# Cross-attention on eight cores: query operands loaded and rounded first, a warm-up tile, later token keys, bias on VectorE

**Profile.** The page is one execution under the profiler, slowest core; times in us unless marked ns, Lnnn a source line. Parts: engine busy times, 40 slices in busy tenths (PEclk is TensorE's granted clock), DMA queues, the critical chain, the costliest instruction groups (busy, mean ns, idle before and its releaser), DMA issues.

```text
span 145.4 us, 2991 instructions; the slowest of 8 cores (141.0 to 145.4 us)
## 1 busy us (share of the span) xinstructions
PE 129.1 (89%) x1102; PEld 116.8 (80%) x1102; DVE 67.7 (47%) x120; ACT 54.4 (37%) x134; POOL 37.8 (26%) x40
## 2 busy tenths in 40 slices
PE   0069999999997999999999979999999999399992
PEld 0057898899997999999999947667779999299991
DVE  0073153134194871976697994543020568603031
ACT  0373060010095152084547749998472330010000
POOL 7300400003008100010904969940000006900000
PEclk9999999999999999999999999999999999869999
DMA  3999999999236500660000000000000391000422
GB/s 92 227 312 292 339 320 328 350 303 351 118 91 220 237 0 7 211 239 0 5 0 0 0 0 5 2 5 2 5 0 5 87 334 32 0 5 0 180 90 90
DMA packets 4558, 17.75 MB, mean 122 GB/s; under 512 B 862, under 2 KB 1374, under 8 KB 3776
## 3 DMA queue, kind: packets, MB, share of 16 engines
q1 hardware_dynamic: 4544, 17.56, 36.9%
HBM read 16.25 MB, written 1.31 MB: 121 GB/s over the span
## 4 chain that ended last, share of the span: by engine, by line
PE 80%; DVE 7%; issue 4%; ACT 3%; DMA 3%; SPq 0%; DVEq 0%; ACTq 0%
PE PS L679 15%; PE PS L733 12%; PE PS L914 10%; PE PS L871 6%; PE PS L863 5%; PE PS L762 4%; PE PS L815 4%; PE PS L850 4%; PE PS L667 3%; DMA wq_f<-in_wq 3%; PE PS L825 3%; PE PS L796 3%; PE PS L701 2%; PE PS L781 2%; DVE p2s L631 2%
## 5 line engine op out<-in xcount | busy, mean ns | idle before, releaser
L529 DVE TENSOR_REDUCE mpart<-PS 98x4 f32<-98x1024 f32 x16 | 18.7, 1212 | 1.2 <-PE PS L762 1.2
L733 PEld LDWEIGHTS PS<-fold,xT 128*128 128x128 f32 x160 | 18.5, 192 | 0.1
L733 PE MATMUL PS<-fold,xT 128*128 128x56 f32 (+1 forms) x160 | 18.6, 272 | 0.0
L679 PE MATMUL PS<-x_hi,wq_hi 128*128 128x512 f32 x25 | 9.8, 479 | 8.7 <-ACT wq_hi L357 8.7
L416 ACT ACTIVATE e<-PS 128x784 f32<-128x784 f32 x16 | 13.2, 830 | 3.0 <-PE PS L850 2.8
L400 ACT ACTIVATE ex<-PS,neg 128x124 f32<-128x124 f32 x32 | 11.2, 366 | 6.4 <-DVE neg L536 6.4
L914 PE MATMUL PS<-wo_hi,oT_hi 128*128 128x320 f32 x40 | 13.1, 327 | 0.0
L914 PE MATMUL PS<-wo_lo,oT_hi 128*128 128x320 f32 x40 | 13.0, 325 | 0.0
L914 PE MATMUL PS<-wo_hi,oT_lo 128*128 128x320 f32 x40 | 12.9, 322 | 0.0
L679 PEld LDWEIGHTS PS<-x_hi,wq_hi 128*128 128x128 f32 x25 | 5.2, 216 | 9.4 <-issue 8.7
L352 POOL TENSOR_TENSOR xres<-xres,bias 128x640 f32<-128x640 f32 x4 | 6.1, 1555 | 25.4 <-DMA bias<-in_bias 25.4
(11 more groups left out here) (113 smaller groups left out, 263.1 us busy)
## 6 DMA issues: line engine op xcount, KB each, us to landing
xT<-in_xt SPq DMA_DIRECT2D x3, 1280.0 KB, 22.1
wq_f<-in_wq SPq DMA_DIRECT2D x5, 320.0 KB, 7.3
wqT<-in_wqT SPq DMA_DIRECT2D x1, 1600.0 KB, 14.3
wo_f<-in_wout SPq DMA_DIRECT2D x1, 1600.0 KB, 6.9
xT<-in_xt SPq DMA_DIRECT2D x5, 256.0 KB, 6.2
xres<-in_xres SPq DMA_DIRECT2D x1, 1280.0 KB, 5.6
wkca<-in_wkca SPq DMA_DIRECT2D x1, 960.0 KB, 10.2
wk<-in_wk SPq DMA_DIRECT2D x1, 960.0 KB, 16.7
```

The source lines that it names most:

```text
L529: nc.vector.tensor_reduce(mpart[:, d % 2 * R:(d % 2 + 1) * R, d // 2], banks(2 * (d % 2))[0:NQ].rearrange("p (h n) -> p h n", h=R), AX.X, ...
L679: last = mul(PS[:, m, :], w[:, k, m * P:(m + 1) * P], xx[:, k, :], start=(k == 0 and n == 0), stop=(k == KT - 1 and n == 2))
L733: last = mul(PS[:, 6 + g % 2, c0:c0 + len(hs) * GW], xT[:, n, j, at:at + P], fold[:, PIECE_AT[j, hs[0]]:PIECE_AT[j, hs[-1]] + 1, :].rearra ...
```

**Timings so far.**

| | before |
|---|---|
| device time, median of 2 | 148.99 us (148.54 to 149.44) |
| profiled execution | 146.91 us, span 145.4 us on core 6, the slowest |
| spans of the eight cores | 141.0 to 145.4 us |
| TensorE matmul busy | 129.1 us (89%), 1102 instructions |
| VectorE, ScalarE, GpSimd busy | 67.7, 54.4, 37.8 us |
| share of the chain that ended last | TensorE 80%, VectorE 7%, issue 4%, ScalarE 3%, DMA 3% |

**Task.**

```python
query = x @ Wq                                   # (2, 2048, 640) @ (640, 640)
hs = mha(query, enc @ Wk, enc @ Wv)              # 8 heads of 80; enc: 124 context rows
ca_q1 = einsum('btc,th->bch', ca, Wq_ca)         # ca: the last 4 context rows ("tokens")
ca_q1 = ca_q1[:, linspace(0, 383, 2048), :]
ca_hs1 = mha(ca_q1, x, x)                        # keys and values: x itself
ca_hs2 = mha(ca_hs1 @ Wq, ca @ Wk_ca, ca @ Wv_ca)
out = (hs + ca_hs2) @ Wout + b_out + x
```

**Modification.**

- Slices of x and Wq get a semaphore each and are all issued ahead of other loads. The small loads (ctxT, masks, ident, caq, wcaT) move from SyncE's queue to ScalarE's, between its roundings; sel moves behind all of x.
- VectorE makes x_hi, ScalarE only wq_hi. ScalarE first runs an Exp of one element.
- VectorE fills a 128x512 tile with ones, and TensorE multiplies it with itself 12 times before the queries.
- `last_key` moves from slice 2 to slice 3; `key_part(0)` and `key_part(1)` move behind the first and second product of slice 4, the second into bank 7.
- VectorE makes the fifth key piece after `fold`.
- The four additions of the bias to xres move from GpSimd to VectorE, behind p2s.

```diff
+            act.wait_ge(one_made, 1)
+            nc.scalar.activation(spare[:, :], one[:, :], ACT.Exp)
             for k in range(KT):
-                act.wait_ge(xq_in[k], 32)
-                copy(x_hi[:, k, :], xT[:, 0, k, :]).then_inc(xwh_made, 1)
-                copy(wq_hi[:, k, :], wq_f[:, k, :]).then_inc(xwh_made, 1)
+                act.wait_ge(wq_s[k], 16)
+                copy(wq_hi[:, k, :], wq_f[:, k, :]).then_inc(wh_made, 1)
+                if k == 0:
+                    act.dma_start(ctxT[:, :, :], ctxT_in).then_inc(wkca_s, 16)
...
+            nc.vector.memset(warm[:, :].bitcast(F32), 1.0).then_inc(warm_made, 1)
             for k in range(KT):
-                dve.wait_ge(xwh_made, 2 * k + 1)
+                dve.wait_ge(xq_in[k], 16)
+                nc.vector.tensor_copy(x_hi[:, k, :], xT[:, 0, k, :]).then_inc(xh_made, 1)
+                dve.wait_ge(xh_made, k + 1)
                 tt(x_lo[:, k, :], xT[:, 0, k, :], x_hi[:, k, :].bitcast(F32), sub).then_inc(xwl_made, 1)
...
-            pool.wait_ge(xres_s, 32)
-            for i in range(RT):
-                nc.gpsimd.tensor_tensor(xres[:, i, :], xres[:, i, :], bias[:, :], ALU.add).then_inc(xb_made, 1)
...
             tt(p2s[:, 1, :], p2[:, :], p2s[:, 0, :].bitcast(F32), sub).then_inc(p2l_made, 1)
+            dve.wait_ge(xres_s, 32)
+            for i in range(RT):
+                tt(xres[:, i, :], xres[:, i, :], bias[:, :], ALU.add).then_inc(xb_made, 1)
...
-                    if k == 2:
+                    if k == 3:
                         last_key(at // CT, at % CT)
...
+            pe.wait_ge(warm_made, 1)
+            for n in range(12):
+                mul(PS[:, 7, :], warm[:, 0:P], warm[:, :], start=True, stop=True)
             for k in range(KT):
                 if k == 4:
                     pe.wait_ge(small_in, SMALL)
                     pe.wait_ge(as_made, 1)
                     tokens_T(7).then_inc(aTm_ps, 1)
-                    key_part(0)
                 for n in range(3):
                     queries(k, n)
-                    if k == 4 and n == 0:
-                        key_part(1)
+                    if k == 4 and n < 2:
+                        key_part(n)
```

More of the change, by code:

```diff
@@ L65 @@
 LATE.update({2 * RT + 1 + n: ("w", n) for n in range(4)})
-UNIT_BANK = {("k", 0): 5, ("k", 1): 5, ("v", 0): 6, ("v", 1): 7, ("u", 0): 5}
+UNIT_BANK = {("k", 0): 5, ("k", 1): 7, ("v", 0): 6, ("v", 1): 7, ("u", 0): 5}
 UNIT_BANK.update({("b", n): bank for n, bank in enumerate((5, 5, 5, 5, 5, 6, 7, 5))})
@@ L122, in build @@
         one = sb("one", [P, 1])
+        spare = sb("spare", [P, 1])
+        warm = sb("warm", [P, CHUNK], F32R)
         vs_hi = sb("vs_hi", [NK, STRIP], F32R)
@@ L214, in build @@
         xq_in = [sem(f"xq_in{k}") for k in range(KT)]
+        wq_s = [sem(f"wq_in{k}") for k in range(KT)]
         small_in, wkca_s, wqT_s, sel_s = sem("small_in"), sem("wkca_in"), sem("wqT_in"), sem("sel_in")
@@ L218, in build @@
         stored = [sem("stored0"), sem("stored1")]
-        xwh_made, xwl_made, a_ps, qh_made, ql_made = sem("xwh_made"), sem("xwl_made"), sem("a_ps"), sem("qh_made"), sem("ql_made")
+        xh_made, wh_made, warm_made = sem("xh_made"), sem("wh_made"), sem("warm_made")
+        xwl_made, a_ps, qh_made, ql_made = sem("xwl_made"), sem("a_ps"), sem("qh_made"), sem("ql_made")
         k_made, v_made, y_made, strip_zero, one_made = (sem("k_made"), sem("v_made"), sem("y_made"), sem("strip_zero"),
@@ L251, in _ @@
                 sp.dma_start(xT[:, 0, k, :], xt_in[0, :, k, :]).then_inc(xq_in[k], 16)
-                sp.dma_start(wq_f[:, k, :], wq_in[k]).then_inc(xq_in[k], 16)
-                if k == 2:
[L254 to L257, removed]
+                sp.dma_start(wq_f[:, k, :], wq_in[k]).then_inc(wq_s[k], 16)
+            sp.dma_start(wkca[:, :, :], wkca_in).then_inc(wkca_s, 16)
             sp.dma_start(wqT[:, :, :], wqT_in).then_inc(wqT_s, 16)
@@ L260, in _ @@
             sp.dma_start(xT[:, 1], xt_in[1]).then_inc(xc_in[1], 16)
-            sp.dma_start(sel_f[:, :], sel_in).then_inc(sel_s, 16)
             for n in range(2, CHUNKS):
                 sp.dma_start(xT[:, n], xt_in[n]).then_inc(xc_in[n], 16)
+            sp.dma_start(sel_f[:, :], sel_in).then_inc(sel_s, 16)
             sp.wait_ge(a_ps, KT)
@@ L357, in copy @@
                 return nc.scalar.activation(to, of, ACT.Copy)
+            act.wait_ge(one_made, 1)
+            nc.scalar.activation(spare[:, :], one[:, :], ACT.Exp)
             for k in range(KT):
-                act.wait_ge(xq_in[k], 32)
-                copy(x_hi[:, k, :], xT[:, 0, k, :]).then_inc(xwh_made, 1)
-                copy(wq_hi[:, k, :], wq_f[:, k, :]).then_inc(xwh_made, 1)
+                act.wait_ge(wq_s[k], 16)
+                copy(wq_hi[:, k, :], wq_f[:, k, :]).then_inc(wh_made, 1)
+                if k == 0:
+                    act.dma_start(ctxT[:, :, :], ctxT_in).then_inc(wkca_s, 16)
+                if k == 1:
+                    act.dma_start(masks[:, :], masks_in).then_inc(small_in, 16)
+                    act.dma_start(ident[:, :], ident_in).then_inc(small_in, 16)
+                if k == 2:
+                    act.dma_start(caq[:, :], caq_in).then_inc(small_in, 16)
+                    act.dma_start(wcaT[:, :, :], wcaT_in).then_inc(small_in, 16)
             def key_part(n):
@@ L461, in _ @@
             tokens = caq[:, :].unsqueeze(1).unsqueeze(1).broadcast_to([NQ, NH, 2, NT])
+            nc.vector.memset(warm[:, :].bitcast(F32), 1.0).then_inc(warm_made, 1)
             for k in range(KT):
-                dve.wait_ge(xwh_made, 2 * k + 1)
+                dve.wait_ge(xq_in[k], 16)
+                nc.vector.tensor_copy(x_hi[:, k, :], xT[:, 0, k, :]).then_inc(xh_made, 1)
+                dve.wait_ge(xh_made, k + 1)
                 tt(x_lo[:, k, :], xT[:, 0, k, :], x_hi[:, k, :].bitcast(F32), sub).then_inc(xwl_made, 1)
-                dve.wait_ge(xwh_made, 2 * k + 2)
+                dve.wait_ge(wh_made, k + 1)
                 tt(wq_lo[:, k, :], wq_f[:, k, :], wq_hi[:, k, :].bitcast(F32), sub).then_inc(xwl_made, 1)
-                if k == 2:
+                if k == 3:
                     dve.wait_ge(small_in, SMALL)
@@ L490, in _, with key_pieces @@
             set_rows(aTm, 7, aTm_made)
-            for j in range(KT):
+            def key_pieces(j):
                 hs = heads_of(j)
@@ L497, in _ @@
                    head_scale[:, j, hs[0]:hs[-1] + 1].unsqueeze(2).broadcast_to([P, len(hs), NK]), mult).then_inc(kf_made, 1)
+            for j in range(4):
+                key_pieces(j)
             dve.wait_ge(fold_ps, 1)
@@ L504, in _ @@
                    head_one[:, j, hs[0]:hs[-1] + 1].unsqueeze(2).broadcast_to([P, len(hs), YW]), mult).then_inc(fold_made, 1)
+            key_pieces(4)
             for m in range(KT):
@@ L674, in queries @@
                 if n == 0:
-                    pe.wait_ge(xwh_made, 2 * k + 2)
+                    pe.wait_ge(xh_made, k + 1)
+                    pe.wait_ge(wh_made, k + 1)
                 else:
@@ L695, in key_part @@
             def key_part(n):
-                pe.wait_ge(*((ckd_made, 1), (k_made, 1))[n])
+                pe.wait_ge(*((ckd_made, 1), (aTm_made, SETS))[n])
                 pe.wait_ge(wk_s, 16)
@@ L722, in folded @@
                 if g == 1:
-                    pe.wait_ge(aTm_made, SETS)
+                    pe.wait_ge(k_made, 2)
                 if n and g % 2 == 0:
```

**After the run.** Change in run time: +4.6%.

The changed kernel takes 155.33 us (median of 11 runs) against 148.53 us for the kernel before (median of 10): a ratio of 1.046, 95% interval 1.0423 to 1.0496. It is slower by 4.6%, where 4% faster was forecast.

The account below looks back on a forecast made before the run. TensorE was taken to bound the kernel from its first matmul at 8.70 us. Core 6 would lose 3.3 + 3.9 = 7.2 us, but with core 5 slowest, 5.9 us came off the metric: 143.1 us, range 140.6 to 145.6 us.

Parts of the forecast that it names:

- That real work can start at about 6.8 us: Kernel start: table load ahead of the data and x rounding on VectorE let TensorE start 1.9 us sooner.
- That twelve warm-up multiplications put the slow stretch into the wait, for 2.4 us less: Kernel start: twelve slow-pace matmuls fill about 5 us of waiting, so the first fifteen real ones run faster, 2.4 us less.
- That the later loads take only about 1 us back: Slice 4 needs ckb straight after the token keys, and wqT and wk some 4 us sooner: about 1 us back.
- A rival that was named: Waits through slice 4 halve TensorE's pace again, additions delay results until the end: about 148 us; no chance of its own.
- The end: Kernel tail: bias additions on VectorE behind p2s remove a 2.45 us wait and 1.4 us of slow matmuls on core 6.
- The sum: Slowest core's total: core 5, full clock, only 1.3 us of wait at the tail, would end near 139.5 to 140 us.

**Why the prediction was wrong.**

**The main cause.** The change puts two loads of the token keys behind everything that TensorE doesn't need yet, and TensorE, which starts earlier, runs into them. On the slowest core the weights of the token keys, wkca (960 KB), now behind all ten slices of x and Wq, were there at 20.8 us, while TensorE needed them at 17.5 us. wcaT (10 KB), one of the small tiles, moved to ScalarE's queue and issued at 11.93 us, took 19.1 us to land. Standing still at wkca, TensorE lost its clock: 0.50, the level of 1.2 GHz, from about 22 to 45 us on the slowest core. With the same late loads, but the waits filled with multiplications, the granted clock stayed at 0.998 or more on all cores and the kernel took 151.24 us instead of 155.33 us. With wkca and the small tiles back in their old places and the short waits left over filled, it took 145.18 us (on another chip; a ratio of 0.9836 to the kernel before). Up to the first multiplication with xT the kernel lost 11.4 us (52.3 us instead of 40.9 us). Of these, 5.3 us are the half clock from the fold on (17.5 us where the filled kernel took 12.2 us); the other 6.1 us are the start of the fold of Wq with the token keys at 34.8 us instead of 28.7 us (31.4 us less the 2.7 us of key products that no longer precede it).

**That real work can start at about 6.8 us: right, and undersized.** It started at 6.13 us instead of 8.70 us. The early table load and the split of the roundings do what was said.

**That twelve warm-up multiplications put the slow stretch into the wait, for 2.4 us less: right as a mechanism, worth nothing here.** The first fifteen matmuls came 0.23 us apart, where they had come 0.39 us apart before. But with the twelve multiplications taken out again the kernel took 155.32 us against 155.33 us. The time gained was waited away at the loads. The Trainium skill ("TensorE: Matmul & The Clock Gate", What's actually happening) says that "the default state is throttled, and activity releases the throttle"; the pace in the warm-up (twelve multiplications in 4.42 us, then 0.23 us for one) and the fall to 0.50 behind a wait of 3.33 us agree.

**That the later loads take only about 1 us back: the step that failed.** The start was to be 3.3 us shorter in all; it was 11.4 us longer. The prediction priced wqT and wk, the large loads for the fold and the context keys, and ckb, which VectorE makes from the token keys. The wait for ckb was 1.6 us; wqT and wk were in time: wqT landed at 26.2 us and wk at 29.1 us (7.29 + 18.9 and 7.97 + 21.1), with the fold at 34.8 us. It never worked out when wkca lands. The profile before had the rows (core 6; ctx_rep waits for ctxT and wkca, as_ for the small tiles):

```profile
7.48 0.58 SPq L257 DMA_DIRECT2D wcaT<-in_wcaT  x1
14.68 0.42 POOL L295 COPY ctx_rep<-ctxT 128x288 f32<-128x288 f32 x1 [9.61 <-DMA wkca<-in_wkca]
16.04 0.31 DVE L470 CAST as_<-caq 98x64 fp32r<-98x64 f32 x1 [3.09 <-DMA wcaT<-in_wcaT]
```

wkca was there at 14.7 us, behind six of the ten slices. The four slices now ahead of it too (1.15 MB) add 3.6 us at some 320 GB/s, so an estimate from these rows is 18.3 us, already later than the 17.5 us at which TensorE wanted it; it was 20.8 us. And the prediction didn't follow the small tiles into ScalarE's queue, nor see that VectorE waits for them inside the loop that also rounds the last slice: it stood 15.3 us there. In SyncE's queue, ahead of the last slices, wcaT had landed by 16.0 us, within 8.6 us. The Trainium skill ("DMA: Bandwidth & Descriptors", Issuing engines are not separate DMA queues) says that loads run on the same 16 DMA engines whichever engine starts them, and interleave; the trace agrees, with 10 KB that took 19.1 us while some 330 GB/s flowed.

**A rival that was named came true in part, and at too small a price.** It was that TensorE keeps waiting in the last slice of the queries, that its pace halves again, and that the bias additions delay the results: about 148 us. The waits and the half pace came, the delay at the end did not, and the kernel still took 155.33 us; slower by over 2% had been given a chance of 0.01. The profile before had a hint: near the end a single wait of 2.45 us for p2s was followed by twelve matmuls 0.265 us apart instead of 0.147 us. The prediction counted this as gain at the end and didn't carry it to the start, where it moved new waits in.

**The end: right.** The forecast was that p2s is slow because GpSimd adds the bias beside it. With that part alone the kernel took 145.88 us against 149.1 us (ratio 0.9753), the casts 0.18 us instead of up to 1.53 us, and the four additions on VectorE, 3.03 us, delayed nothing. Forecast were 3.9 us less at the end of one core; between the slowest cores it was 4.2 us. The Trainium skill ("Advanced Engine Details and Errata", VectorE Performance Modes, Mode Summary) says that VectorE's second SBUF port is shared with GpSimd, so that GpSimd's instructions and VectorE's two-port ones can block each other; the two durations agree, and one of GpSimd's four additions took 1.52 us (6.09 us in all), as long as the slowest cast.

**The sum.** The forecast for the core that was to end last is loose: 143.7 us less 3.3 us and 1.3 us is 139.1 us, not 139.5 to 140 us. It decided nothing.

**No gain from the start is shown.** The best variant of the whole change has a ratio of 0.9836 (0.9676 to 0.9996), the bias alone 0.9753 (0.9641 to 0.9864). In the best variant TensorE reaches its first multiplication with xT at 41.1 to 42.5 us, against 40.9 us on the slowest core before (on another chip).

**What stays open.** Why one core keeps its clock after a wait of 1.45 us and another loses it after 1.26 us in the same run, with the loads back in place; whether the late small tiles alone would hold the kernel at 155 us; and how much of the 1.2 us by which the best variant missed its expected range is the granted clock of 0.81 on that chip.

**What to carry to other kernels.**

Before you start an engine earlier, list for each operand the time at which it lands, by its place in the whole stream of loads, and the new time at which it is wanted; a small load put on another queue isn't ahead of the large ones. A wait of TensorE costs its length and then perhaps half the pace of what follows: here 5.3 us more from the fold on, behind a wait of 3.3 us. And try the parts of a change apart: moving the bias alone gave 2.5%, which the loads hid.

**What was not expected of the hardware.**

- The length of a wait doesn't tell what it costs: core 0 of the changed kernel waited 1.6 us for wkca and fell to 0.50 one microsecond after it resumed, and with the loads back in place one core kept 1.00 through the slice after 1.45 us. Without the warm-up, core 0 waited 2.05 us for wkca and kept 1.00 through the slice.
- Once at 0.50 the clock stayed there for over 20 us though TensorE was busy for nearly all of it, but for one wait of 1.6 us. The end of it:

```profile
36.00:42.00 6.00, 6.00 (x26) 5.62 (x26) 0.00 (x0) 0.00 (x0) 0.88 (x2) 0.50 0.32 115
42.00:45.00 3.00, 3.00 (x16) 3.00 (x16) 0.00 (x0) 0.00 (x0) 0.00 (x0) 0.50 0.00 0
45.00:46.00 1.00, 1.00 (x7) 1.00 (x7) 0.00 (x0) 0.00 (x0) 0.00 (x0) 0.56 0.00 0
46.00:47.00 1.00, 1.00 (x11) 0.96 (x10) 0.00 (x0) 0.33 (x1) 0.00 (x0) 1.00 0.00 0
```

These are windows of core 7 of the changed kernel. It came back during the 24 key products that run from 41.63 us without others between them.
- A granted clock of 0.81, between the two levels, on a whole chip, in the kernel with the loads back and the waits filled: from about 14 us, to 21 us on one die and 29 us on the other. The Trainium skill ("TensorE: Matmul & The Clock Gate", Seeing it yourself) names 13/16 as a peak-current limit once three cores of a die run dense matmuls; the value agrees. But here it ended while the matmuls went on, and the other chip granted 1.00 to the same start on all eight cores (the changed kernel with its waits filled).
